# Graph network on one core: the load of x ahead of the store of the split products, and another setup

### Which function is being tuned?

```python
def _mlp(x, W1, b1, g, beta, W2, b2):
    h = x @ W1 + b1
    mu, var = jnp.mean(h, -1, keepdims=True), jnp.var(h, -1, keepdims=True)
    h = (h - mu) * jax.lax.rsqrt(var + 1e-5) * g + beta
    return jax.nn.gelu(h, approximate=False) @ W2 + b2

# slots (128, 64, 128), adjacency (128, 64, 64), all float32; hidden width 128
ei = jnp.broadcast_to(slots[:, :, None, :], (b, n, n, d))
ej = jnp.broadcast_to(slots[:, None, :, :], (b, n, n, d))
edge_out = _mlp(jnp.concatenate([ei, ej], -1), We1, be1, ge, bge, We2, be2)
w = adjacency * (1.0 - jnp.eye(n))
messages = jnp.einsum('bij,bijd->bid', w, edge_out)
delta = _mlp(jnp.concatenate([slots, messages], -1), Wn1, bn1, gn, bgn, Wn2, bn2)
return slots + delta
```

### What was edited?

In the steady loop the load of x for quad k+3 is issued ahead of the store of the split products of quad k+2, where it was issued behind it. In the setup, the squares, the low parts, and the deviations of the first quad move from POOL to DVE, and its high parts are copied by ACT straight out of PSUM; the setup steps on DVE, ACT, POOL, PE and SyncE stand in another order; one of the two zero fills of `wsel` moves from POOL to ACT. For the last quads the node output is issued at unit 3, behind the weighted sum, where it was at unit 1. The diff, without the lines that declare semaphores:

```diff
--- before.py
+++ after.py
...
...
@@ -280,9 +282,9 @@
             load_x(Quad(1))
             sp.dma_start(w2[:], w2_in).then_inc(w2_loaded, 16)
             store_products(Quad(0))
-            load_g(Quad(0), 0)
             store_rT(Quad(0))
             store_std(Quad(0))
+            load_g(Quad(0), 0)
             load_r(Quad(0))
             sp.wait_ge(lsta_const, 2)
             load_s(Quad(0), 0)
@@ -301,10 +303,10 @@
                     load_r(k + 1)
                     load_g(k + 1, 0)
                     load_s(k + 1, 0)
+                if (k + 3).exists():
+                    load_x(k + 3)
                 if (k + 2).exists():
                     store_products(k + 2)
-                if (k + 3).exists():
-                    load_x(k + 3)
 
             schedule(iteration)
             for n in range(2):
@@ -320,7 +322,7 @@
 
             def split(k):
 
-                pool.wait_ge(ab_done, k.count())
+                pool.wait_ge(ab_done, k.c)
                 if (k - 1).exists():
                     pool.wait_ge(ab_stored, (k - 1).count(16))
                 nc.gpsimd.tensor_copy(ab_hl[:, :, :, 0], ab[:]).then_inc(hi_done, 1)
@@ -406,23 +408,21 @@
                 nc.gpsimd.tensor_tensor(n1[:], hpre[:], rstd[:].unsqueeze(2).to_broadcast([128, 2, D]),
                                         ALU.mult).then_inc(n1_done, 1)
 
+            nc.gpsimd.memset(zero[:], 0.0).then_inc(zero_done, 1)
             nc.gpsimd.memset(wsel[0][:], 0.0).then_inc(pool_const, 1)
             nc.gpsimd.memset(eps[:], EPS).then_inc(pool_const, 1)
             nc.gpsimd.memset(minus_half[:], -0.5).then_inc(pool_const, 1)
             for n, c in enumerate(NEWTON_C):
                 nc.gpsimd.memset(newton_c[:, n:n + 1], 3 * c * c).then_inc(pool_const, 1)
             nc.gpsimd.memset(g[:, :, :, D:D + 1], 1.0).then_inc(ones_done, 1)
-            squares(Quad(0))
             pool.wait_ge(pool_const, 6)
             pool.wait_ge(const_loaded, 16)
-            split(Quad(0))
+            pool.wait_ge(gconst_done, 1)
             squares(Quad(1))
             select_weights(Quad(0))
-            deviations(Quad(0))
             split(Quad(1))
-            nc.gpsimd.memset(wsel[1][:], 0.0).then_inc(pool_const, 1)
-            pool.wait_ge(pool_const, 7)
             pool.wait_ge(w2_loaded, 16)
+            pool.wait_ge(wsel_zero, 1)
 
             def iteration(k):
                 if (k + 1).exists():
@@ -455,8 +455,7 @@
 
             def copy_ab(k, src):
                 act.wait_ge(ab_full, k.count())
-                if (k - 1).exists():
-                    act.wait_ge(lo_done, (k - 1).count())
+                act.wait_ge(lo_done, (k - 1).count())
                 nc.scalar.copy(ab[:].rearrange("q a m f -> q (a m f)"), src).then_inc(ab_done, 1)
 
             def copy_rT(k):
@@ -500,20 +499,23 @@
                 nc.scalar.copy(gmov[n][K_S:128], gconst[K_S:128].rearrange("q t f -> q (t f)").unsqueeze(1)
                                .to_broadcast([32, 4, 4 * D])).then_inc(gmov_const, 1)
 
-            act.wait_ge(pool_const, 6)
-            nc.scalar.activation(warm[:], eps[:], ACT.Gelu)
+            act.wait_ge(zero_done, 1)
+            nc.scalar.activation(warm[:, 0:1], zero[:], ACT.Gelu)
+            nc.scalar.copy(wsel[1][:].rearrange("q t s -> q (t s)"),
+                           zero[:].to_broadcast([128, UNITS * TILES * SLOT])).then_inc(wsel_zero, 1)
+            act.wait_ge(centred, 1)
+            copy_abT(Quad(0))
+            act.wait_ge(ab_full, 1)
+            nc.scalar.copy(ab_hl[:, :, :, 0], first_ab[0].rearrange("q (a m f) -> q a m f", a=2, m=2)).then_inc(hi_done, 1)
             act.wait_ge(select_loaded, 16)
             lsta_constants(0)
-            act.wait_ge(centred, 1)
-            copy_abT(Quad(0))
-            copy_ab(Quad(0), first_ab[0])
+            copy_abT(Quad(1))
+            copy_rT(Quad(0))
             lsta_constants(1)
-            copy_abT(Quad(1))
-            copy_ab(Quad(1), first_ab[1])
-            copy_rT(Quad(0))
             act.wait_ge(gconst_done, 1)
             for n in range(2):
                 gmov_constants(n)
+            copy_ab(Quad(1), first_ab[1])
             act.wait_ge(w2_loaded, 16)
 
             def iteration(k):
@@ -580,6 +582,28 @@
                                 in0=nt[:, 1, a].rearrange("q (jl h) -> q jl h", h=2), scalar=3 * c * c,
                                 in1=y[:, a].rearrange("q (jl h) -> q jl h", h=2), op0=ALU.add, op1=ALU.mult)
                         last.then_inc(r_done, 1)
+
+            def first_squares():
+                dve.wait_ge(abT_done, 1)
+                nc.vector.tensor_tensor(sq[:], abT[:], abT[:], ALU.mult).then_inc(sq_done, 1)
+
+            def first_low_parts():
+                dve.wait_ge(hi_done, 1)
+                nc.vector.tensor_tensor(ab_hl[:, :, :, 1], first_ab[0].rearrange("q (a m f) -> q a m f", a=2, m=2),
+                                        ab_hl[:, :, :, 0].bitcast(F32), ALU.subtract).then_inc(lo_done, 1)
+
+            def first_deviations():
+                dve.wait_ge(r_done, 1)
+                v = ve[:].rearrange("q a (jl h) -> q a jl h", h=2)
+                rv = r[:].rearrange("q jl a h -> q a jl h")
+                nc.vector.tensor_tensor(std[:].rearrange("q a (jl h) -> q a jl h", h=2), v, rv, ALU.mult).then_inc(std_done, 1)
+                for c in range(2):
+                    last = nc.vector.tensor_tensor(s_hl[:, :, c].rearrange("q a (jl h) -> q a jl h", h=2), v, rv, ALU.mult)
+                last.then_inc(s_hi_done, 1)
+                dve.wait_ge(std_done, 1)
+                dve.wait_ge(s_hi_done, 1)
+                nc.vector.tensor_tensor(s_hl[:, :, 2:4], std[:].unsqueeze(2).to_broadcast([128, 2, 2, N]),
+                                        s_hl[:, :, 0:2].bitcast(F32), ALU.subtract).then_inc(s_done, 1)
 
             def node_sum(k):
                 dve.wait_ge(h_full, k.count())
@@ -645,6 +669,12 @@
             link(nc.vector.tensor_scalar(grow[q, 0], bias[2], rowmask[q, 2, 0:1], None, ALU.mult))
             link(nc.vector.scalar_tensor_tensor(out=grow[q, 1], in0=bias[3], scalar=rowmask[q, 3, 0:1],
                                                 in1=grow[q, 0], op0=ALU.mult, op1=ALU.add))
+            first_squares()
+            first_low_parts()
+            variance(Quad(0))
+            first_guess(Quad(0))
+            first_newton()
+            first_deviations()
             for tl in range(4):
                 last = nc.vector.scalar_tensor_tensor(out=gconst[q, tl], in0=bias[0], scalar=rowmask[q, 0, tl:tl + 1],
                                                       in1=grow[q, 1], op0=ALU.mult, op1=ALU.add)
@@ -653,9 +683,6 @@
                 last = nc.vector.scalar_tensor_tensor(out=gconst[q, tl], in0=bias[1], scalar=rowmask[q, 1, tl:tl + 1],
                                                       in1=gconst[q, tl], op0=ALU.mult, op1=ALU.add)
             last.then_inc(gconst_done, 1)
-            variance(Quad(0))
-            first_guess(Quad(0))
-            first_newton()
             variance(Quad(1))
             first_guess(Quad(1))
 
@@ -794,9 +821,9 @@
             node_products(Quad(0), first_ab[0])
             pe.wait_ge(abT_done, 1)
             feature_products(Quad(1))
+            node_products(Quad(1), first_ab[1])
             pe.wait_ge(const_loaded, 16)
             variances(Quad(0), first_v)
-            node_products(Quad(1), first_ab[1])
             transpose_r(Quad(0), first_r)
             pe.wait_ge(abT_done, 2)
             variances(Quad(1), p)
@@ -808,9 +835,10 @@
                 for u in range(UNITS):
                     if k.exists():
                         if k.unit(u) == 1:
-                            pe.wait_ge(ab_done, 2)
+                            pe.wait_ge(ab_done, 1)
                         if k.unit(u) == 2:
                             pe.wait_ge(rT_done, 1)
+                            pe.wait_ge(lo_done, 1)
                         u_product(k, u)
                     if u == 1 and k.c == 0:
                         pe.wait_ge(w2_loaded, 16)
@@ -819,7 +847,7 @@
                         nc.tensor.matmul(p[:, 0:D], w2[:, WE2T:WE2T + D], wn1[:, 1], start=True, stop=True)
                         nc.tensor.matmul(p[:, D:2 * D], w2[:, BE2_BC:BE2_BC + D], wn1[:, 1], start=True,
                                          stop=True).then_inc(fold_full, 1)
-                    if u == 1 and old.exists():
+                    if u == 1 and old.exists() and k.exists():
                         node_output(old)
                     if u == 3 and two:
                         if old.exists():
@@ -827,7 +855,7 @@
                         elif k.c == 0:
                             pe.wait_ge(fold_done, 1)
                         else:
-                            pe.wait_ge(ab_done, (k + 1).count())
+                            pe.wait_ge(ab_done, k.c + 1)
                         feature_products(k + 2)
```

(6 more changed lines are left out.)

### What does the profiler show before the change?

The page is one execution under the profiler, slowest core; times in us unless marked ns, Lnnn a source line. Parts: engine busy times, 40 slices in busy tenths (PEclk is TensorE's granted clock), DMA queues, the critical chain, the costliest instruction groups (busy, mean ns, idle before and its releaser), DMA issues.

```text
span 850.3 us, 25478 instructions
## 1 busy us (share of the span) xinstructions
PE 740.6 (87%) x10916; PEld 567.9 (67%) x10916; DVE 674.8 (79%) x811; ACT 581.4 (68%) x518; POOL 472.8 (56%) x832
## 2 busy tenths in 40 slices
PE   4688998888989989998899989888998888988995
PEld 3566776666767667776677766666776666766774
DVE  5868987669768879787789868878788779767994
ACT  4467776667657767676677767766677677656874
POOL 5665554655446655556655546665456655456612
PEclk8789999899989999999999999999899999999998
DMA  6666556565456674575665555775466565465640
GB/s 188 145 153 145 136 128 140 119 161 118 104 119 161 162 158 114 110 165 122 159 141 142 126 136 125 163 162 128 96 158 147 135 165 129 95 140 137 138 98 13
DMA packets 176304, 114.38 MB, mean 135 GB/s; under 512 B 54848, under 2 KB 165440, under 8 KB 176192
## 3 DMA queue, kind: packets, MB, share of 16 engines
q1 hardware_dynamic: 176192, 112.75, 57.2%
HBM read 81.27 MB, written 31.46 MB: 133 GB/s over the span
## 4 chain that ended last, share of the span: by engine, by line
PE 38%; DMA 22%; DVE 16%; issue 12%; POOL 7%; ACT 3%; SPq 2%; POOLq 0%
DMA xin<-in_xw 21%; PE up L737 15%; PE msg L759 14%; DVE z L616 11%; POOL ab_hl L328 4%; PE p L700 3%; POOL ab_hl L326 2%; ACT ab L460 2%; PE p L701 2%; PE p L776 2%; PE p L775 2%; DVE hpre L589 1%; SPq L231 1%; PE p L768 1%; DVE stats L595 1%
## 5 line engine op out<-in xcount | busy, mean ns | idle before, releaser
L616 DVE TENSOR_TENSOR z<-up,rwa 128x1024 f32<-128x1024 f32 x512 | 603.9, 1218 | 150.2 <-PE up L737 147.8
L493 ACT ACTIVATE g<-z 128x2048 f32<-128x2048 f32 x256 | 491.8, 1921 | 135.7 <-DVE z L616 135.1
L737 PE MATMUL up<-gmov,lsta 114*128 114x512 f32 x1024 | 319.0, 434 | 10.3 <-DMA lsta<-store_s 7.9
L759 PE MATMUL msg<-g,wsel 128*32 128x129 f32 x8192 | 291.3, 285 | 0.1
L759 PEld LDWEIGHTS msg<-g,wsel 128*32 128x32 f32 x8192 | 218.2, 113 | 51.1 <-issue 34.7
L737 PEld LDWEIGHTS up<-gmov,lsta 114*128 114x128 f32 x1024 | 186.2, 202 | 85.1 <-issue 61.6
L400 POOL TENSOR_TENSOR vpe<-mv,eps 128x2 f32<-128x2 f32 x32 | 6.3, 198 | 188.8 <-DVE mv L599 188.8
L700 PE MATMUL p<-xin,w1c 128*128 128x256 f32 x64 | 26.2, 497 | 85.5 <-DMA xin<-in_xw 79.0
L700 PEld LDWEIGHTS p<-xin,w1c 128*128 128x128 f32 x64 | 11.2, 220 | 98.1 <-issue 91.4
L453 ACT ACTIVATE abT<-p,be1c_col 128x256 f32<-128x256 f32 x32 | 15.2, 474 | 73.0 <-PE p L701 72.9
L376 POOL TENSOR_TENSOR wsel<-xin,const 128x512 f32<-128x512 f32 x32 | 35.6, 1114 | 45.0 <-PE msg L759 44.7
(11 more groups left out here) (107 smaller groups left out, 722.2 us busy)
## 6 DMA issues: line engine op xcount, KB each, us to landing
gmov<-store_ab SPq DMA_DIRECT2D x64, 512.0 KB, 5.7
xin<-in_xw SPq DMA_DIRECT2D x32, 576.0 KB, 6.1
store_ab<-ab_hl SPq DMA_DIRECT2D x32, 512.0 KB, 3.7
gmov<-store_ab SPq DMA_DIRECT2D x64, 256.0 KB, 6.6
store_s<-s_hl SPq DMA_DIRECT2D x32, 256.0 KB, 4.0
lsta<-store_s SPq DMA_DIRECT2D x128, 64.0 KB
out_x<-outs SPq DMA_DIRECT2D x32, 128.0 KB, 6.7
store_r<-rT SPq DMA_DIRECT2D x32, 64.0 KB, 1.8
```

The costliest lines, as they stand in the source:

```text
L493: nc.scalar.activation(g[:, s:s + 2, :, 0:D].rearrange("q s t f -> q (s t) f"), z[:, s:s + 2].rearrange("q s t f -> q (s t) f"), ACT.Gelu) ...
L616: nc.vector.tensor_tensor(z[:, u % Z_RING], up[k.unit(u) % U_RING][:], rv.unsqueeze(2).to_broadcast([128, TILES, D]), ALU.mult).then_inc(z ...
L737: last = nc.tensor.matmul(up[n % U_RING][:, 4 * par:4 * par + 4, :].rearrange("q t f -> q (t f)"), selector[:, h], gmov[pair][0:K_ROWS, 2 ...
L759: last = nc.tensor.matmul(msg[32 * c:32 * c + 32, 0:D + 1], ws[:, at0:at0 + 32], g[:, u % Z_RING, tile, 0:D + 1], start=(u % 8 == 0 and tl ...
```

### What were the times without the change?

| quantity | value |
|---|---|
| time, median of 3 runs | 849.8 us (847.77 to 851.64) |
| the profiled execution, its own time | 852.51 us |
| its span | 850.3 us |
| PE, DVE, ACT, POOL busy | 740.6, 674.8, 581.4, 472.8 us |
| mean granted clock of PE | 0.945 of full speed |
| first `u_product` starts | 27.9 us |
| x loads of quads 3 and 31 issued | 49.04 and 770.47 us, 28 quads apart |
| data moved by DMA | 114.38 MB, mean 135 GB/s |

### Did it help?

The edit saved 10.5% of the run time.

The changed kernel took 763.5 us as the median of four runs (755.29 to 765.71), beside 850.72 us for the kernel before on the same chip. The ratio is 0.8947 with a 95% interval of 0.886 to 0.9035: about 87 us less. The profiled execution took 755.29 us, with a span of 753.2 us.

A forecast was written before the change was run, and what follows sets the result against it. The matrix engine was taken to bound the steady loop, stopping once a quad for x. From 849.8 us, about 95 (3.3 in each of 29 quads) and 3.5 of setup come off: 752 us, range 740 to 775.

The forecast's parts named there:

- The stop goes: Steady loop, unit 3 of each quad: x load issued about 5 us earlier covers the longest wait of 4.1; wait gone.
- The stop costs twice: Steady loop, PE: each stop costs idle time and slower matmuls after it; without it the clock is near 1.00.
- The quad comes to 22.5 us: Steady loop: 21.99 us of PE work, 0.3 of gaps, 0.3 of DVE coupling; 25.8 now, 3.3 us less per quad.
- The way to slower: Unit 0: next quad's first-half loads come 4 us late beside x load; about 857 us; chance of slower 0.03.
- The setup brings 3 to 4 us: Setup: first product, waiting 7.9 us for selector rows, comes 3 to 4 us forward; shorter DVE steps, earlier ACT copy.
- The number: Whole kernel: 849.8 - 95 - 3.5 is about 752 us, range 740 to 775.

### Why was the prediction right, and where a term was off?

The main cause of the measured outcome is the stop of the matrix engine for the x load, once in each of 29 quads. The load stood on SyncE's queue behind a store that had to wait for POOL's split; with the two issues exchanged and nothing else changed, the kernel took 759.19 us, ratio 0.8933, as the whole change did with 763.5 us and 0.8947.

**The stop goes.** The forecast was that a load issued some 5 us earlier covers the longest wait of 4.1 us. It was right: 79.0 us of waits for x became none. The x load now goes out 5.6 us ahead of the store, by the median. It takes longer to land, 7.0 us instead of 6.1, which cost nothing, as it still lands 1.9 us or more before its first use.

**The stop costs twice.** The forecast took the slow clock after each stop as part of its price. The two traces bear it out and give the parts: over 28 quads 61.4 us less idle time and 32.4 us less busy time for the same matmuls. The trial that left the load late and only filled about 1.9 us of each stop with matmuls that nobody uses brought PE's busy time without them to 611.4 us and the kernel to 826.55 us from 854.78: the fall of the clock came from the idle time. The clock reads 1.00, which is 2.4 GHz, before the longer stops and 0.50, which is 1.2 GHz, right after several of them, as in the 3 us behind a stop of 3.86 us that ended at 750.38 us. By the traces' record of the clock it fell at 17 of the 29 stops of the kernel before and once in the loop of the changed kernel. The Trainium skill, page "TensorE: Matmul & The Clock Gate", section "Part 1: The HAM clock gate (the "warmup" mystery)", states that the slow clock is the default and that activity releases it. The traces agree: the matmuls added to the stops raised the mean clock of the loop from 0.95 to 1.00.

**The quad comes to 22.5 us.** It came to 22.4, in part by luck, since two errors in this term cancelled. To 21.99 us of PE's own work I had added 0.3 us of gaps and 0.3 us for the coupling with DVE; quads that nothing stops take 21.74 us with PE busy all the time, so neither was there. And I had put nothing for a new wait at the start of a quad, which took 18.5 us over the run, 0.6 us a quad.

**The way to slower.** I had named it as a danger and left it out of the sum: the x load runs beside the loads of the next quad's first half, and the stop would move there, for about 857 us, a price for which I gave no sum. It happened at a small scale, 18.5 us in 20 waits, the longest 2.2 us, where the kernel before showed 2.2 us in 5. With a fifth buffer and the x load issued behind the loads of the second half, the waits for these loads went to 5.7 us, of which 2.9 at the start of a quad, and the kernel to 742.98 us. Between the two profiled executions that is 11.5 us, which the waits explain; between the medians it is 20.5 us, and the other 9 lie in executions of which no trace was kept.

**The setup brings 3 to 4 us.** This term failed. The steps on DVE were as much faster as I thought: the store of the deviations was issued at 17.17 instead of 20.30. But the first product came only 0.7 us earlier, 27.23 instead of 27.90. In the chain that ended last, the setup of the kernel before, then of the changed one (start us, length us, what):

```profile
20.30 3.46 DMA store_s<-s_hl
...
24.64 3.13 DMA lsta<-store_s
```

```profile
17.17 2.85 DMA store_s<-s_hl
...
20.90 6.19 DMA lsta<-store_s
```

The selector load took 6.19 us instead of 3.13. What stands ahead of it on the queue changed: the two loads of `gmov`, 768 KB together, were issued at 16.57 and 17.31 and are now at 17.70 and 18.44, behind the store. Before, they had landed by 22.93 us, ahead of the selector load's issue; now they land by 24.32, so they are still under way when the selector load goes out 3.7 us earlier. I had moved the issue forward and kept the old landing time. That the transfers in front are the reason is read off these times and wasn't tried alone. The Trainium skill, page "DMA: Bandwidth & Descriptors", section "Queues, rings and completion order", says that on each DMA engine the descriptors of a queue are consumed in ring order, which would fit. The 0.7 us are hardly more than what differs between executions. With the new setup the first product started at 27.23 us here, at 27.49 with the fifth buffer and at 28.02 with the move in the loop put back; with the old setup at 27.90, at 28.31 with the move in the loop alone and at 28.38 with the stops filled. The means are 0.6 us apart.

**The number.** 752 was given for the likeliest time; the profiled execution took 755.29 and the median is 763.5. The missing 3 us of setup are about the first difference. The rest is the spread of the changed kernel, 755.29 to 765.71. Its slower executions show a lower mean clock (0.975 to 0.980 beside 0.982), but where in them the time went isn't shown, and the kernel with the fifth buffer read 0.978 to 0.986 with times only 1 us apart.

### What carries over to other kernels?

On a queue that issues in program order, a load that waits for little should not stand behind a store that waits for a late result: look at when its own conditions are met, and at who stops for it. Price a stop of the matrix engine by its idle time and by the slow matmuls after it, here 2 to 1. When a load is issued earlier, ask next which transfers it now runs beside and who waits for those: the same 576 KB half a quad away were worth another 20 us by the medians, and in the setup an issue 3.7 us earlier brought almost nothing, by the times because the transfers ahead of it had moved back.

### What did the runs show of the hardware that was not expected?

- A load is held up by one that is issued behind it on the same queue. With the 576 KB x load issued 0.1 us behind them, the loads of a quad's first half took 8.5 to 9.7 us from the first issue to the product that waited for them. In the same execution it was 7.4 us in the last two quads, where no x load is left to issue, and 7.2 to 7.6 us in the kernel with the fifth buffer, which issues x elsewhere.
- Stops of like length end differently. In the changed kernel one of 2.16 us was followed by a clock of 0.69 over the next 4 us. With the move in the loop alone the 4 us behind a stop of 2.22 us showed 1.00, and in the kernel before so did those behind one of 2.92 us. The kernels with stops also spread more from execution to execution: 755.29 to 765.71 us for the changed one, 742.73 to 743.78 us with these waits nearly gone. That the one makes the other is likely but not shown, as no trace of the slower executions was kept.
- Some small DVE steps took longer while POOL worked on a large tile. In the setup of the kernel before, a DVE step on 128x128 took 1.13 us beside POOL's squares, and the one on 128x3 took 4.16 us beside POOL's zero fill of 3.52 us; in the changed kernel, with those POOL steps elsewhere, the same two took 0.29 and 0.17 us. The large DVE step of the loop (128x1024, 1.22 us) doesn't show this, nor does a DVE reduction over 128x256 that started at 3.86 us beside the first zero fill: it took 0.42 us, and 0.41 elsewhere. No run here isolates it, and it lay off the path that set the end.
